# DCA softmax moved two steps down attention's loop, unused products in one burst ahead of it, layer statistics inside it

## The edit

Three things. First, the DCA softmax: its maxima and subtraction on VectorE move behind the copy of step 0, the exponential behind ScalarE's exponentials of step 1, the sums to step 2, the turn from step 2 to step 4. The DCA scores are made in two halves around the main scores of step 2. Second, the unused products: nine of them between the DCA groups are gone; seven stand behind the spread of the query rows, four ahead of the DCA scores and sixteen ahead of the loop. Third, the row statistics: those of a finished tile are taken in the loop, as soon as the tile is added to X, and those of the next batch's tiles at steps 16, 17, 18 and 20, so that the batch's end keeps one tile's.

```diff
@@ -64,10 +64,11 @@
 
 HALF = 2
 FILLERS = 4
-DCA_TURN = 2
+DCA_MAX, DCA_SUM, DCA_TURN = 0, 2, 4
 RG = 32
 B_AT, C_AT = DR, RG + DR
 JOIN_AT = (15, 23)
+STATS_AT = (16, 17, 18, 20)
 FIRST_TASK = 2
 TASKS = 2 * LT + 1
 DENSE = 8
@@ -149,6 +150,7 @@
     aff = sb("aff", [P, 6])
     wsum = sb("wsum", [P, (KT + 2 * KC) * H])
     st6 = sb("st6", [P, LT, 6])
+    st4 = sb("st4", [P, LT, 6])
     mv = sb("mv", [P, LT, 2])
     std = sb("std", [P, LT])
     rstd = sb("rstd", [P, LT])
@@ -711,8 +713,6 @@
                     query_scaled(i)
                 exps(0)
                 exps(1)
-                act.wait_ge(sd_used.sem, sd_used.at(b, 1))
-                act.activation(Pd, Pd, ACT.Exp).then_inc(pd_exp.sem, 1)
                 exps(2)
                 for it in range(NIT):
                     act.wait_ge(t_ready.sem, t_ready.at(b, it + 1))
@@ -724,6 +724,9 @@
                         act.activation(PdT[:, 1], ps[:, 5, :], ACT.Copy).then_inc(pdT_a.sem, 1)
                     if it + 3 < NIT:
                         exps(it + 3)
+                    if it == DCA_MAX + 1:
+                        act.wait_ge(sd_used.sem, sd_used.at(b, 1))
+                        act.activation(Pd, Pd, ACT.Exp).then_inc(pd_exp.sem, 1)
                 if b + 1 < B:
                     mixer_in(b, KT)
 
@@ -974,6 +977,7 @@
                 dense(DENSE, 2)
                 pe.wait_ge(rrow_ready.sem, rrow_ready.at(b, 2))
                 rows_out(0, 4, sdr)
+                dense(7, 2)
 
                 def scores(it):
                     t, pair = divmod(it, H // 2)
@@ -989,17 +993,16 @@
                                       K[tile][rows, 0:MAIN], start=True, stop=True)
                     i.then_inc(s_ready.sem, 1)
 
-                def scores_dca():
+                def scores_dca(tokens):
                     pe.wait_ge(qk_final.sem, qk_final.at(b, 8))
                     pe.wait_ge(kbd_ready.sem, kbd_ready.at(b, 1))
-                    for t in range(LT):
+                    for t in tokens:
                         for tile in range(KT):
                             at = (t % 2) * H * DCA + tile * HPT * DCA
                             i = pe.matmul(ps[:, 6 + t // 2, at:at + HPT * DCA], Q[:, tile, t * P:(t + 1) * P],
                                           Kbd[:, tile], start=True, stop=True)
-                        if t < LT - 1:
-                            dense(3, 4)
-                    i.then_inc(sd_ready.sem, 1)
+                        if t == LT - 1:
+                            i.then_inc(sd_ready.sem, 1)
 
                 def turn(it):
                     pe.wait_ge(p_final.sem, p_final.at(b, it + 1))
@@ -1050,8 +1053,12 @@
                 scores(0)
                 pe.wait_ge(vbd_ready.sem, vbd_ready.at(b, 1))
                 scores(1)
-                scores_dca()
+                pe.wait_ge(rb_used.sem, rb_used.at(b, 2 * KT))
+                dense(4, 4)
+                scores_dca((0, 1))
                 scores(2)
+                scores_dca((2, 3))
+                dense(16, 4)
                 def heads_join(t):
                     pe.wait_ge(cT_sb.sem, cT_sb.at(b, t + 1))
                     for k in range(KT):
@@ -1302,15 +1309,16 @@
                 dve.scalar_tensor_tensor(out=X[:, b * LT + t, :], in0=ps[:, 6 + t % 2, :], scalar=tg[:, 2:3],
                                          in1=X[:, b * LT + t, :], op0=ALU.mult, op1=ALU.add).then_inc(o_added.sem, 1)
 
+            def out_stats(b, t):
+                dve.wait_ge(o_added.sem, o_added.at(b, t + 1))
+                return dve.bn_stats(st4[:, t, :], X[:, b * LT + t, :])
+
             def batch_end(b):
                 heads_added(b, 3)
-                dve.wait_ge(o_added.sem, o_added.at(b, LT))
-                for t in range(LT):
-                    i = dve.bn_stats(st6[:, t, :], X[:, b * LT + t, :])
-                o.mark(i)
+                o.mark(out_stats(b, 3))
                 o.wait()
                 for t in range(LT):
-                    i = dve.bn_aggr(mv4[:, b * LT + t, :], st6[:, t, :])
+                    i = dve.bn_aggr(mv4[:, b * LT + t, :], st4[:, t, :])
                 i.then_inc(batch_done.sem, 1)
 
             mixer_in(0, 0)
@@ -1329,7 +1337,8 @@
                 dve.memset(ps[:, 6:8, 0:1], 0.0).then_inc(dAp_zero.sem, 1)
                 dve.wait_ge(loaded, 16 * len(loads))
                 dve.wait_ge(batch_done.sem, batch_done.at(b, 0))
-                ln_stats(b, 0)
+                if b == 0:
+                    ln_stats(b, 0)
                 for e in range(KT):
                     dve.wait_ge(sp_ready.sem, sp_ready.at(b, e + 1))
                     i = dve.scalar_tensor_tensor(out=delta[:, e], in0=ps[:, e, :], scalar=vec("dt_b", e), in1=sp_ln[:, e],
@@ -1494,21 +1503,22 @@
 
                 maxima(0)
                 maxima(1)
-                maxima_dca()
                 over_sums(0)
+                over_sums(1)
                 maxima(2)
-                over_sums(1)
                 for it in range(NIT):
                     if it + 3 < NIT:
                         maxima(it + 3)
                     if it + 2 < NIT:
                         over_sums(it + 2)
-                    if it == 0:
+                    if it == DCA_SUM:
                         over_sums_dca()
                     dve.wait_ge(t_ready.sem, t_ready.at(b, it + 1))
                     if it >= 6:
                         dve.wait_ge(pv_done.sem, pv_done.at(b, (it - 6) // 2 + 1))
                     dve.tensor_copy(PT[:, it % 6, 0], ps[:, 4, :]).then_inc(pt_d.sem, 1)
+                    if it == DCA_MAX:
+                        maxima_dca()
                     if it == DCA_TURN:
                         dve.wait_ge(td_ready.sem, td_ready.at(b, 1))
                         dve.tensor_copy(PdT[:, 0], ps[:, 4, :]).then_inc(pdT_d.sem, 1)
@@ -1516,7 +1526,15 @@
                         heads_out(it // 8 - 1)
                     if it in JOIN_AT:
                         heads_added(b, JOIN_AT.index(it))
+                        out_stats(b, JOIN_AT.index(it))
+                    if b + 1 < B and it in STATS_AT:
+                        t = STATS_AT.index(it)
+                        i = dve.bn_stats(st6[:, t, :], X[:, (b + 1) * LT + t, :])
+                        if t == LT - 1:
+                            o.mark(i)
+                            ln_means(b + 1)
                 heads_added(b, 2)
+                out_stats(b, 2)
                 heads_out(LT - 1)
                 if b + 1 < B:
                     mixer_in(b, KT)
```

## The program it belongs to

```python
# x: (4, 512, 512), ctx: (4, 512, 256)
x = x + tanh(g_xattn[0]) * mixer(ctx, layernorm(x))
x = x + tanh(g_ffn[0]) * ternary_product(layernorm(x))
x = x + tanh(g_xattn[1]) * attention(layernorm(x), ctx)
x = x + tanh(g_ffn[1]) * experts(layernorm(x))

def attention(x, y):                 # H = 16 heads of HD = 32, DCA = 16
    y_dca, y_main = y[:, -DCA:], y[:, :-DCA]          # 16 and 496 keys
    q = ln(heads(x @ Wq + bq))
    k, v = ln(heads(y_main @ Wk + bk)), heads(y_main @ Wv + bv)
    k_dca, v_dca = ln(heads(y_dca @ Wkd + bkd)), heads(y_dca @ Wvd + bvd)
    ctx = softmax(q k^T * SCALE) v  +  softmax(q k_dca^T * SCALE) v_dca
    return ctx @ Wo + bo
```

## Baseline

| what | before |
|---|---|
| median of 3 runs | 2300.26 us |
| the profiled execution: its own time, span | 2290.85 us, 2289.1 us |
| granted TensorE clock, mean (1 is full speed) | 0.898 |
| busy: PE, DVE, ACT, POOL | 81%, 70%, 52%, 49% |
| L1469 maxima (DVE), 128 of them | 151.7 us, 1188 ns each |
| L1015 turning products (PE), 1024 of them | 155.5 us, 301 ns each |
| L988 scores (PE), 512 of them | 150.6 us, 704 ns each |

### One profiled run, no edit

One profiled execution on the slowest core, in us unless ns is written; L12 is line 12 of the kernel. 1 busy time (PEld: TensorE's weight loads), 2 busy tenths in 40 slices (PEclk: granted clock), 3 DMA queues, 4 the chain that ended last, 5 costly groups with the idle time before them and its releaser, 6 DMA issues.

```text
span 2289.1 us, 35010 instructions
## 1 busy us (share of the span) xinstructions
PE 1862.4 (81%) x9819; PEld 1170.9 (51%) x9840; DVE 1605.4 (70%) x1950; ACT 1199.4 (52%) x2085; POOL 1125.7 (49%) x588
## 2 busy tenths in 40 slices
PE   3796897897896997995978998984888888888783
PEld 1343564343553433562434556433777777777673
DVE  7996466995567995557994556514877777877783
ACT  1553364552464453554543542004787787877783
POOL 5460261560351650551630540675777777776663
PEclk8798699898698898797988897997999999999997
DMA  5000000000000000000000005113676676776546
GB/s 209 0 0 1 10 1 1 0 0 1 10 1 1 1 0 12 1 1 1 0 0 1 1 1 202 38 51 89 153 164 127 155 170 143 158 154 151 123 52 109
DMA packets 52523, 131.37 MB, mean 57 GB/s; under 512 B 11258, under 2 KB 11706, under 8 KB 51270
## 3 DMA queue, kind: packets, MB, share of 16 engines
q0 software_dynamic: 32048, 62.79, 15.7%
q1 hardware_dynamic: 20374, 67.28, 8.7%
HBM read 203.33 MB, written 51.08 MB: 111 GB/s over the span
## 4 chain that ended last, share of the span: by engine, by line
PE 17%; issue 9%; DVE 7%; SPq 7%; POOL 4%; ACT 3%; DVEq 2%; DMA 2%; ACTq 1%; POOLq 0%
PE ps L1154 7%; POOL listd L535 4%; ACT wgup L757 2%; PE ps L1015 2%; DVE arena L1360 2%; DVE arena L1357 2%; DVEq L1651 1%; PE ps L988 1%; DMA region<-in_w_gu 1%; SPq L433 1%; SPq L424 1%; SPq L435 1%; SPq L425 1%; SPq L434 1%; SPq L426 1%
## 5 line engine op out<-in xcount | busy, mean ns | idle before, releaser
L523 POOL TENSOR_TENSOR arena<-arena,prob_scale 128x992 f32<-128x992 f32 x128 | 235.0, 1840 | 490.9 <-DVE prob_scale L1482 490.9
L517 POOL TENSOR_TENSOR arena<-arena,Cr 128x2048 f32<-128x2048 f32 (+1 forms) x60 | 263.3, 4389 | 302.0 <-DVE arena L1360 299.3
L555 POOL DMA_INDIRECT out<-region,meta x127 | 289.1, 2276 | 164.0 <-ACT region L789 114.5
L1652 DVE TENSOR_TENSOR wgup<-region,wgup 128x1536 fp32r<-128x1536 f32 x127 | 223.2, 1758 | 129.9 <-issue 97.3
L1154 PE MATMUL ps<-wgup,GTp 128*128 128x384 f32 x1524 | 307.1, 350 | 2.0 <-DVE GTp L1642 2.0
L1154 PE MATMUL ps<-wdnp,aTp 96*128 96x512 f32 x762 | 216.5, 421 | 109.7 <-DVE aTp L1666 109.6
L1154 PEld LDWEIGHTS ps<-wgup,GTp 128*128 128x128 f32 x1524 | 268.4, 194 | 4.3 <-DVE GTp L1642 2.7
L902 PE MATMUL ps<-arena,ident 128*128 128x512 f32 x512 | 241.1, 614 | 8.0 <-DVE arena L1374 6.3
L1469 DVE TENSOR_REDUCE nm<-ps 128x2 f32<-128x992 f32 x128 | 151.7, 1188 | 105.4 <-PE ps L988 105.3
L757 ACT ACTIVATE wgup<-region 128x1536 fp32r x127 | 189.4, 1491 | 68.0 <-issue 30.3
L547 POOL DMA_INDIRECT region<-Hd,meta x127 | 200.8, 1581 | 42.5 <-issue 38.4
(11 more groups left out here) (276 smaller groups left out, 3290.2 us busy)
## 6 DMA issues: line engine op xcount, KB each, us to landing
region<-in_w_gu SPq DMA_DIRECT2D x127, 768.0 KB
region<-in_w_dn SPq DMA_DIRECT2D x127, 384.0 KB
out<-region SPq DMA_DIRECT2D x1, 4352.0 KB, 15.5
Hd<-arena SPq DMA_DIRECT2D x16, 256.0 KB, 6.8
out<-X SPq DMA_DIRECT2D x16, 256.0 KB, 2.0
out<-out POOLq DMA_DIRECT2D x1, 4096.0 KB, 22.7
X<-in_x SPq DMA_DIRECT2D x1, 3072.0 KB
ctx<-in_ctxT SPq DMA_DIRECT2D x4, 512.0 KB, 3.6
```

Of the source, the lines that this page charges most:

```text
L517: pool.tensor_tensor(hs[n % 3][:, :e], hs[n % 3][:, :e], Cr[:, n % 2, :].unsqueeze(1).to_broadcast([P, e, L]), ALU.mult).then_inc(hc_ready ...
L523: pool.tensor_tensor(Pr[s][:, :, 0:MAIN], Pr[s][:, :, 0:MAIN], escale[:, s, :].unsqueeze(2).to_broadcast([P, 2, MAIN]), ALU.mult)\
L555: pool.indirect_dma_start((out, out2)[s % 2], bass.IndirectOffsetOnAxis(meta[:, s, 0:1].bitcast(U32), 0), Yb[:, s % 4], None, compute_op=A ...
L1652: dve.tensor_tensor(wgup[:, u % 2, 1], wgu[:, ds1(at)].rearrange("p a k f -> p (a k) f"), wgup[:, u % 2, 0], ALU.subtract).then_inc(wgu_lo, 1)
```

## A guess before measuring

VectorE's DCA softmax ahead of attention's loop, with half clock after it, and VectorE's statistics at batch ends were taken as the bounds; savings of 13 + 12 + 12 = 37 us gave 2263 us, between 2245 and 2287 us.

## Measured

The edit saved 0.82% of the run time.

The changed kernel took 2286.23 us, the kernel before 2305.21 us beside it (medians of ten runs each): a ratio of 0.9918, 95% interval 0.9896 to 0.9941, so about 19 us less. 2263 us was forecast. The profiled execution after took 2282.46 us, with a span of 2280.7 us and a mean granted clock of 0.905 (before 0.898).

The account below looks back on a forecast made before the run.

Parts of the forecast that it names:

- The statistics: At the batches' ends, row statistics moved into the loop save some 4 us three times plus 2 us: about 13 us.
- The first turn: At the loop's front, without the softmax in the way, the first turn starts about 3 us earlier, four times: 12 us.
- The clock in the loop: Over five loop steps, full speed saves about 9 us, DCA softmax costs over 4; counted 3 a batch, 12 us.
- 13, 12 and 12 us: Forecast savings from statistics at batch ends, earlier first turns, and the clock in the loop; sum 37 us.
- The one fall that I priced as a loss: Ahead of the loop, clock falls in DCA groups, half-speed burst adds 5 us a batch; about 2323 us; slower: 0.03.

## Afterwards

### Why the gain came out at half of what was forecast

**The statistics: right, and they are the measured gain.** I forecast that taking the row statistics off the ends of the batches saves 13 us. In the traces the stretch from the last add to X of a batch to the next batch's delta fell from 6.7, 6.7 and 7.0 us to 2.82 us, and the last batch's end by 1.8 us: 13.7 us in all. Alone, this part made the kernel 0.9937 of before (0.9911 to 0.9963), about 14.5 us less; the changed kernel with the statistics put back was 1.0019 of before (0.9993 to 1.0044). That is the main cause of the outcome, 0.9918: VectorE's statistics lay on the path at the batches' ends and cost nothing in the loop, where VectorE has room: steps 8 to 31 take 68.7 us with and without them.

**The first turn: right in kind, too small.** I forecast that the first turn (the first transposes of probabilities in attention's loop) comes 3 us earlier in each batch. It came 5.8, 5.4, 2.4 and 4.1 us earlier. The rows that I used were of the last batch; in the first two the clock before the change had fallen among the DCA scores already and stayed at half for 37.6 us, and there the gain was largest. It could have come earlier still: without the burst of sixteen unused products ahead of the loop it came another 3.45 us earlier, with the clock just as full.

**The clock in the loop: the step that failed.** I forecast that TensorE enters the loop at full speed, saves 9 us over five steps, pays over 4 us for the DCA softmax on VectorE, and nets 3 us a batch. I added that the clock might still fall in those steps, but gave such a fall no price of its own: of the 9 us I kept 3. TensorE did enter at full speed. But the softmax does not only cost its own time there. Its 2.44 us of VectorE between the copies of steps 0 and 1 leave TensorE idle for 1.93 us, and within some 2 us of the end of that gap, 7.5 to 8.2 us after the first turn, the granted clock falls to half and stays there for about 24 us. The full clock is back 31 to 32 us after the first turn, where it was back after 21 to 23 us before the change. So the DCA turn, now in step 4, and the first weighing of values right behind it both run at half speed: VectorE's copies of steps 2 and 3 are 2.7 us apart and those of steps 4 and 5 10.2 us, where it was 6.6 us (with the DCA turn) and 4.6 us (with the weighing) before. The stretch from the first turn to VectorE's copy of step 8 grew from 32.4 to 36.6 us, on average: a loss of 4.2 us a batch where 3 us were to be won. So the earlier first turn was given back: 17.7 us won in four batches and 16.8 us lost again. Where I had added 13, 12 and 12 us, the traces show 13.7 and 17.7 us won and 16.8 us lost, and another 3.6 us lost in the query projections. My sum took the two effects, full speed and the softmax's gaps, as terms that could be added; the second ends the first. The one fall that I priced as a loss was among the DCA score products ahead of the loop; there the clock stayed full (1.00 in every window up to 1254 us), even with the burst taken out.

**That it is VectorE's softmax work, shown by moving it.** With the DCA maxima and exponential put under the burst, the gap of 1.93 us was gone, the fall came 10.9 us after the first turn, at the next gaps of 1.59 and 1.13 us, and the stretch took 33.3 us. With the sums ahead of the loop too, and GpSimd's scaling a step earlier, the fall came at the DCA turn's two waits of about 0.95 us each, the stretch took 30.0 us and the kernel 2252.93 us, a ratio of 0.9778 (0.9719 to 0.9836). With the turn left out as well the clock never fell there, and the stretch took 22.2 us. I had expected the first of these moves to be enough (24 us and a gain of 35 to 50 us): it was not, since each DCA part left in the loop was followed by a fall. The ordinary turns do not bring it, since they all ran in the last variant. That the DCA turn brings it by its two waits, and not by the 1.06 us of transposes that it adds, is argued and not shown.

The Trainium skill, "TensorE: Matmul & The Clock Gate", Part 1, says that half speed is the gate's default and that activity releases it; of this the traces show the two levels, with 0.50 and 1.00 as the only ones that the granted clock stays at. The same page of the Trainium skill, section "HAM oscillation", tells of a loop that pays for a recurring wait each time anew by starting at half speed. Here it is the four batches that pay, with about 24 us at 0.50 in each. The waits of that loop are given as about 3 to 5 us; here the fall came behind a shorter one of 1.93 us, and the measurement decides.

**What stays open.** The two spans differ by 8.4 us, the medians by 19 us. The profiled execution before, 2290.85 us, was faster than any of the ten that were timed (2294.98 to 2311.72 us). The part behind attention, the same code in all, took 915.8 us in the profile after, 917.2 us before, 930.8 us with the statistics alone, and 907.5 us with the whole DCA softmax but its turn ahead of the loop. So single spans are not compared here, but stages. Up to the last add to X of the last batch, which leaves that part out, the profiled executions took 1371.9 us before the change, 1364.9 us after it, 1357.8 us with the statistics alone, 1374.3 us with the statistics put back, and 1341.3 us with the softmax but its turn ahead of the loop. Of that last kernel's ratio of 0.9778, some 51 us, the trace thus shows 31 us up to there, the statistics among them; where the rest comes from is open. The ratios of the two halves of the change multiply to 0.9937 x 1.0019 = 0.9956, within their uncertainty of the measured 0.9918; whether they gain a little more together was not settled.

### What to carry to other kernels

Work that moves into a pipelined loop is free only where the engine that takes it has room and nobody waits behind it: row statistics in VectorE's late steps cost nothing, 2.4 us of softmax between two of its copies cost TensorE a gap of 1.9 us and then some 24 us at half clock. Unused products ahead of a gap did not protect the clock from it: with and without the burst the fall came about 7.5 us after the first turn. What paid was to let real work of another engine run beside it: with the DCA maxima, exponential and sums under the burst, where VectorE had been idle for 5.2 us, the loop's front took 30.0 us instead of 36.6 in each batch. Whether the same order without the burst is faster still was not tested. And put a price on the first gap of a stretch before counting the full speed that comes ahead of it.

### What the runs showed that was not expected

- Short gaps can be enough, but their length alone does not decide. The clock fell behind a single gap of 1.93 us; within the second of two gaps of 1.59 and 1.13 us, 2.1 us apart; and behind two of 0.97 and 0.94 us, 1.06 us apart. Where this last pair was gone too, it stayed full, with two gaps of 0.7 us left. But in the changed kernel a gap of 1.15 us among the query projections, at full clock, was followed by no fall for 26 us in any batch, and one of 1.57 us in the last three mixers by none for 11 us. What TensorE has to do around a gap for the clock to hold was not tested.
- The DCA scores, 64 columns a product, run at full clock without unused products among them, if TensorE comes to them busy: 1.00 in every window there, against 0.50 before, where it had idled for 1.66 us and 1.04 us just ahead of them.
- The same code takes one of two times, by where the clock's changes fall. From the first query projection to the first maxima of the first batch it was 24.85 us in the changed kernel and 26.69 us in the one without the burst, though the two do not differ up to there. A difference of 2 us in one stage of one execution shows nothing yet. But in the last three batches it was 24.85 us in the kernel before and with the statistics alone, and 26.5 to 26.7 us in 14 of 15 batches of the five kernels with a changed loop front, the one without the DCA turn not counted. Whether the change itself brings these 1.8 us a batch, 3.6 us more in all for the changed kernel, was not tested.
